# One core, a chain of six graph convolutions: the first layer is worked tile by tile, from SBUF, in the stage that makes the adjacency

### What does this kernel compute?

```python
seg = dst * R + edge_types                                # R = 5
msg = h[src]
sums = segment_sum(msg, seg, num_segments=N_NODES * R).reshape(N_NODES, R, -1)
cnt = segment_sum(ones, seg, num_segments=N_NODES * R).reshape(N_NODES, R, 1)
mean = sums / maximum(cnt, 1.0)
h = einsum('nrd,rde->ne', mean, W) + h @ root + bias      # with relu after the first two of three
```

### What does the change do?

One program, `adjacency_and_first_layer`, takes the place of `build_adjacency` and of the first `conv_layer`. In pass `t` TensorE counts tile `t` in 16 units of 8 matmuls (4 banks of PSUM instead of 8, two units in flight), and between the units it multiplies tile `t-1`, from the SBUF buffer that the counts were moved to, with the features: 250 matmuls of 128 columns, where a group of the old layer had 250 of 512 columns. ScalarE moves all of PSUM's counts, VectorE adds the types into `total` from the same buffer, and the rest of tile `t-2` (weights, relu, root product) is done in between. `adj` and `sum_adj` are still stored for the later layers. The counts of edges by type move from GpSimd to VectorE, and the lists are turned per tile, in two halves.

```diff
-        parts = [sb("parts0", [P, T, 2, D], HF)]
+        parts = [sb(f"parts{i}", [P, T, 2, D], HF) for i in range(2)]
...
             prologue(nc, A, locals())
-            if upto >= 1:
-                build_adjacency(nc, locals())
-        parts.append(sb("parts1", [P, T, 2, D], HF))
+            overflow_edges(nc, locals(), 0, R, False, rcnt, w_rel[:, 0:R])
+            adjacency_and_first_layer(nc, locals())
...
-            dict(rels=R, stream=adj, scale=rcnt, w=w_rel[:, 0:R], root=w_root[:, 1], bias=bias_0[:, 1], make_sum=True),
...
+def adjacency_and_first_layer(nc, m):
...
         hot_low = sb("hot_low_b", [P, 2, P, OH], HF)
         hot_code = sb("hot_code_b", [P, 2, C, OH], HF)
         batch = sb("batch", [P, 2, 2, C, NB], HF)
...
+        total = sb("total", [P, 2, 2, T, NB], HF)
+        sums = [sb(f"sums_b{i}", [P, P], FP) for i in range(2)]
+        acc, h, h_t = sb("acc_b", [P, D], FP), sb("h_b", [P, 1, D], FP), sb("h_t_b", [P, P], FP)
+        of_rel = batch[:, 1].rearrange("p h c n -> p (h c n)")[:, 0:R * T * KB].rearrange("p (r t k) -> p r t k", r=R, t=T)
...
+        def halves(t):
+            return 1 if isinstance(t, int) and t == T - 1 else 2
+        def units(t):
+            return [(k, v, h_) for k in range(2) for v in range(EIGHTS) for h_ in range(halves(t))]
+        def places(t):
+            return 6 if isinstance(t, int) and t >= T else len(units(t))
...
+        def units_before(t):
+            return t * (4 * EIGHTS)
         with programs(nc) as block:
...
+                def make_hot(t, k, to, codes, n):
+                    wait(dve, used, units_before(t) + (k - 1) * 2 * EIGHTS)
+                    dve.tensor_tensor(to[:, k], count_to[:, 0:n, :],
+                                      codes[:, bass.ds(t, 1), k * OH:k * OH + OH].broadcast_to([P, n, OH]),
                                       ALU.is_equal).then_inc(hot, 1)
...
+                def count():
+                    for r in range(R):
+                        v(dve.tensor_scalar(of_rel[:, r], rel_v[:, :, :], float(r + 1), None, ALU.is_equal))
...
+                def sum_relation(t, e, r):
+                    n = halves(t)
+                    to = total[:, e, 0:n]
+                    of = lambda q: batch[:, e, 0:n, q * T:(q + 1) * T, :]
+                    if r == 1:
+                        wait(dve, evicted, units_before(t) + len(units(t)))
+                        wait(dve, total_out[e], (t - e) * 16)
+                        dve.tensor_tensor(to, of(0), of(1), ALU.add).then_inc(summed, 1)
+                    else:
+                        dve.wait_ge(summed, t * (R - 1) + (r - 1))
+                        dve.tensor_tensor(to, to, of(r), ALU.add).then_inc(summed, 1)
+                def add(t, r):
+                    dve.wait_ge(weighed, t * R + (r + 1))
+                    if r:
+                        dve.wait_ge(acc_done, t * R + r)
+                    else:
+                        wait(dve, h_done, t)
+                    dve.scalar_tensor_tensor(acc[:, :], psum[6][:, 0:D], rcnt[:, bass.ds(t, 1), r],
+                                             acc[:, :] if r else base[:, bass.ds(t, 1), :].rearrange("p o d -> p (o d)"),
+                                             ALU.mult, ALU.add).then_inc(acc_done, 1)
+                def end_tile(t):
+                    dve.wait_ge(acc_done, t * R + R)
+                    wait(dve, turned, t)
+                    wait(dve, parted, t * 2)
+                    dve.tensor_scalar(h[:, 0, :], acc[:, :], 0.0, None, ALU.max).then_inc(h_done, 1)
+                    dve.wait_ge(h_done, t + 1)
...
+                def add_base(t):
+                    dve.wait_ge(based, t + 1)
+                    dve.tensor_tensor(base[:, bass.ds(t, 1), :].rearrange("p o d -> p (o d)"), psum[7][:, D:2 * D], bias, ALU.add) \
+                        .then_inc(base_added, 1)
+                def one_pass(t, e):
+                    here = has(t, 0)
+                    if here:
+                        make_hot(t, 1, hot_low, low_t, P)
+                    if has(t, 2):
+                        add(t - 2, R - 1)
+                        end_tile(t - 2)
+                    if here:
+                        make_hot(t, 1, hot_code, code_t, C)
+                    if isinstance(t, int) and t == 0:
+                        count()
+                    behind = has(t, 1)
+                    if behind:
+                        sum_relation(t - 1, 1 - e, 1)
+                        add(t - 1, 0)
+                        sum_relation(t - 1, 1 - e, 2)
+                    if has(t, -1):
+                        make_hot(t + 1, 0, hot_low, low_t, P)
+                    if has(t, 2):
+                        add_base(t - 2)
+                    if behind:
+                        add(t - 1, 1)
+                        sum_relation(t - 1, 1 - e, 3)
+                        add(t - 1, 2)
+                    if has(t, -1):
+                        make_hot(t + 1, 0, hot_code, code_t, C)
+                    if behind:
+                        sum_relation(t - 1, 1 - e, 4)
+                        add(t - 1, 3)
                 make_hot(0, 0, hot_low, low_t, P)
                 make_hot(0, 0, hot_code, code_t, C)
...
+                def evict(t, e, x):
+                    k, v, half = units(t)[x]
+                    if x == 0:
+                        if isinstance(t, int) and t == 1:
+                            act.wait_ge(counted, 1)
+                        wait(act, store[e], (t - e) * 16)
+                        if has(t, 2):
+                            act.wait_ge(summed, (t - 1) * (R - 1))
+                    act.wait_ge(used, units_before(t) + (x + 1))
+                    at = k * OH + v * 8
+                    act.activation(batch[:, e, half, :, at:at + 8],
+                                   banks[:, half * 1024:half * 1024 + 1024].rearrange("p (n c) -> p c n", c=P)[:, 0:C, :],
+                                   ACT.Copy).then_inc(evicted, 1)
+                def copy_sums(t, r, s):
+                    n = halves(t) * NB
+                    act.wait_ge(aggregated, t * R + (r + 1))
+                    wait(act, weighed, t * R + (r - 1))
+                    act.activation(sums[s][:, 0:n], psum[4 + s][:, 0:n], ACT.Copy, scale=m["unscales"][:, 0:1]) \
+                        .then_inc(sums_copied, 1)
...
+                def count(t, x):
+                    k, v, half = units(t)[x]
+                    if (v, half) == (0, 0):
+                        pe.wait_ge(hot, t * 4 + (k * 2 + 2))
+                    wait(pe, evicted, units_before(t) + ((x - 1) if halves(t) == 2 else x or -1))
+                    rows = slice(half * KB, half * KB + KB)
+                    for n in range(8):
+                        i = v * 8 + n
+                        last = pe.matmul(banks[:, half * 1024 + n * P:half * 1024 + n * P + C], hot_low[rows, k, :, i],
+                                         hot_code[rows, k, :, i], start=True, stop=True)
+                    last.then_inc(used, 1)
+                def aggregate(t, e, a, b):
+                    n = halves(t)
+                    if a == 0:
+                        pe.wait_ge(evicted, units_before(t) + len(units(t)))
+                    for at in range(a, b):
+                        r, tile, part = at // MATMULS, at % MATMULS // 2, at % 2
+                        s = (e + r) % 2
+                        if at % MATMULS == 0:
+                            wait(pe, sums_copied, t * R + (r - 1))
+                        one = pe.matmul(psum[4 + s][:, 0:n * NB].rearrange("p (h n) -> p h n", n=NB), now[:, tile, part, :],
+                                        batch[:, e, 0:n, r * T + tile, :], start=at % MATMULS == 0, stop=at % MATMULS == MATMULS - 1)
+                        if at % MATMULS == MATMULS - 1:
+                            one.then_inc(aggregated, 1)
+                def weigh(t, r, s):
+                    pe.wait_ge(sums_copied, t * R + (r + 1))
+                    wait(pe, acc_done, t * R + r)
+                    pe.matmul(psum[6][:, 0:D], sums[s][:, :], w[:, r, :], start=True, stop=True).then_inc(weighed, 1)
+                def turn(t):
+                    pe.wait_ge(h_done, t + 1)
+                    wait(pe, base_added, t)
+                    pe.transpose(psum[7][:, 0:P], h[:, 0, :], ident[:, :]).then_inc(turned, 1)
+                def root_product(t):
+                    pe.wait_ge(h_copied, t + 1)
+                    pe.matmul(psum[7][:, D:2 * D], h_t[:, :], root, start=True, stop=True).then_inc(based, 1)
+                def one_pass(t, e):
+                    weighs, n = due(t, 2), places(t)
+                    for x in range(n):
+                        if has(t, 0):
+                            count(t, x)
+                        if x and has(t, 1):
+                            aggregate(t - 1, 1 - e, (x - 1) * R * MATMULS // (n - 1), x * R * MATMULS // (n - 1))
+                        if has(t, 2):
```

(198 more changed lines are left out.)

109 lines of the change are left out of this document (28 added, 81 removed).

### What did one profiled run look like?

One profiled execution on the slowest core, in us unless ns is written; L12 is line 12 of the kernel. 1 busy time (PEld: TensorE's weight loads), 2 busy tenths in 40 slices (PEclk: granted clock), 3 DMA queues, 4 the chain that ended last, 5 costly groups with the idle time before them and its releaser, 6 DMA issues. The chain is left out here.

```text
span 3346.0 us, 42982 instructions
## 1 busy us (share of the span) xinstructions
PE 1832.6 (55%) x12048; PEld 1011.5 (30%) x12048; DVE 2012.4 (60%) x9226; ACT 740.6 (22%) x1618; POOL 1109.9 (33%) x1136
## 2 busy tenths in 40 slices
PE   1699997999889998999968788000000000000000
PEld 1456554555535554555544344000000000000000
DVE  7787774576534442111135323278888888888886
ACT  1477771000000000001001101022222222222322
POOL 6720000000000002300000004677777777777751
PEclk8555557999989999999979799555555555555555
DMA  3255668999698885988678257322222222222210
GB/s 105 100 245 250 264 264 309 334 332 316 226 319 275 274 274 169 338 273 276 222 232 258 96 184 256 87 55 54 55 55 54 55 55 54 55 55 54 52 39 15
DMA packets 332359, 584.28 MB, mean 175 GB/s; under 512 B 29680, under 2 KB 303406, under 8 KB 325782
## 3 DMA queue, kind: packets, MB, share of 16 engines
q1 hardware_dynamic: 289094, 489.50, 42.2%
q0 software_dynamic: 39168, 90.90, 10.5%
q10 hardware_dynamic: 3920, 2.03, 0.2%
HBM read 454.84 MB, written 127.54 MB: 174 GB/s over the span
## 5 line engine op out<-in xcount | busy, mean ns | idle before, releaser
L1176 PE MATMUL bank<-l_slot,parts 128*128 128x512 f16 (+1 forms) x6300 | 1244.7, 357 | 61.9 <-DMA l_slot<-adj 43.3
L1559 POOL DMA_INDIRECT g_ring<-table,g_source x764 | 726.2, 950 | 261.4 <-issue 235.3
L1176 PEld LDWEIGHTS bank<-l_slot,parts 128*128 128x128 f16 x6300 | 556.6, 99 | 679.8 <-DMA l_slot<-adj 44.6
L753 PE MATMUL bank<-b_hot_code_b,b_hot_low_b 64*128 64x125 f16 x3136 | 380.3, 403 | 40.5 <-ACT b_batch L664 18.0
L1300 DVE SCALAR_TENSOR_TENSOR l_acc<-bank,rcnt,l_acc 128x128 f32<-128x128 f32 x300 | 85.4, 345 | 494.4 <-PE bank L1187 494.2
L1216 ACT ACTIVATE l_sums<-bank,unscales 128x512 f32<-128x512 f32 (+1 forms) x126 | 79.9, 634 | 1313.9 <-PE bank L1176 1313.9
L664 ACT ACTIVATE b_batch<-bank 128x1000 f16<-128x1000 f32 x316 | 295.7, 1002 | 123.8 <-PE bank L753 123.6
L1621 ACT ACTIVATE parts<-g_ring,g_c 128x128 f32<-128x128 f32 x764 | 227.4, 386 | 410.9 <-DVE g_c L1779 410.9
L753 PEld LDWEIGHTS bank<-b_hot_code_b,b_hot_low_b 64*128 64x128 f16 x3136 | 238.6, 148 | 182.0 <-ACT b_batch L664 69.6
L1795 DVE SCALAR_TENSOR_TENSOR bank<-bank,g_ab,parts 128x128 f32<-128x128 f32 x876 | 242.7, 352 | 54.8 <-ACT parts L1621 51.1
L1397 POOL DMA_DIRECT2D sum_adj<-l_total x14 | 11.9, 853 | 721.6 <-DVE l_total L1290 721.6
(11 more groups left out here) (279 smaller groups left out, 2036.2 us busy)
## 6 DMA issues: line engine op xcount, KB each, us to landing
l_slot<-adj SPq DMA_DIRECT2D x90, 1664.0 KB, 7.5
l_slot<-adj SPq DMA_DIRECT2D x90, 1536.0 KB, 6.9
adj<-b_batch SPq DMA_DIRECT2D x49, 2000.0 KB, 6.2
l_slot<-sum_adj SPq DMA_DIRECT2D x18, 1664.0 KB, 8.6
l_slot<-sum_adj SPq DMA_DIRECT2D x18, 1536.0 KB, 8.6
g_ring<-table,g_source POOLq DMA_INDIRECT x764, 2.6
sum_adj<-l_total POOLq DMA_DIRECT2D x6, 1664.0 KB, 8.5
l_column<-sum_adj SPq DMA_DIRECT2D x6, 1664.0 KB, 11.8
```

Source lines behind the costliest of these rows:

```text
L753: last = pe.matmul(area(v, j)[:, n * P:n * P + C], hot_low[rows, k % 2, :, i], hot_code[rows, k % 2, :, i], start=True, stop=True)
L1176: one = pe.matmul(bank, now[:, a, part, :], slot[hb % slots][:, 0:n, (a - a0) * NB:(a - a0 + 1) * NB], start=(k == 0 and a == 0 and part = ...
L1559: pool.indirect_dma_start(l.ring[:, k, t, :], None, table, bass.IndirectOffsetOnAxis(l.source[:, k, t:t + 1], 0)) \
```

### How fast was the old version?

| what | value |
|---|---|
| median of 3 runs | 3346.07 us |
| the profiled execution, and its span | 3347.6 us, 3346.0 us |
| mean granted TensorE clock over the span | 0.719 |
| adjacency: first one-hot starts, last count matmul starts | 110.2 us, 521.3 us |
| first layer: first and last addition into `total` start | 547.1 us, 918.0 us |
| TensorE from 920 to 930 us | 0.82 us busy |
| TensorE over the span | 1832.6 us busy, 55% |
| VectorE over the span | 2012.4 us busy, 60% |

### What did the forecast say?

TensorE bounded both old stages; per new tile it needs 24 us, put at 25.5 for VectorE's waits. 24 passes, 612 us, plus 38 us make 650 in place of 811 us, so 3185 us, range 3120 to 3290.

### Faster or slower?

The edit cost 23.0% of the run time.

The kernel takes 4118.35 us (median of 4 runs, 4116.02 to 4119.26) against 3346.35 us before: a ratio of 1.230, 95% interval 1.228 to 1.233. It is 772 us slower; 3185 us was forecast.

A forecast was written before the change was run, and what follows sets the result against it.

The forecast's parts named there:

- 128 counts at half of 118 ns, 7.6 us a tile: TensorE's count matmuls in the new stage: 128 per tile at half of 118 ns, at the full clock, 7.6 us.
- The clock rises once full-array products stand between the counts: New stage: full-array products between counts lift TensorE's clock from 0.50 to full, as within 5 us in the old layer.
- the strongest way to the other side: Half-array counts hold the clock at 0.50: tile 46 us, stage 1180 us, kernel 3715 us; slower kernel given 0.10.
- Products of 128 columns, a quarter of the time of those of 512: Adjacency-feature products per tile: 250 of 128 columns, each a quarter of 222 ns, 13.9 us; extra weight loading looks cheap.
- ScalarE and VectorE do not bound the stage: Per tile of the new stage ScalarE takes 18 us and VectorE 20 us, beside 24 us of TensorE; neither bounds alone.
- 25.5 us a tile: Time per tile of the new stage: TensorE's 24 us, put at 25.5 because VectorE waits in order for both others.
- Reading `adj` back hardly mattered: The first layer's reading back of adj goes, but the layer hardly waited for it; no saving was given.

The follow-up runs named there:

- run 246: Not a run's label: in "with products after each run 246 ns", run means eight counts of one half; a count took 246 ns in the changed kernel, 4118.35 us.

### Why was the prediction wrong?

The forecast was 3185 us, 161 us less than before; the kernel got 772 us slower. Two kinds of matmul fill the stage: counts (64 rows by 125 columns, they make the adjacency) and products (128 rows by 128 columns, adjacency with features). The main cause of the 772 us is the count. It reads its operands from elements 64 bytes apart, and a count starts about 225 ns after its neighbour on the same half of the array, at a granted clock of 0.50 and of 0.89 alike. Before the change the two halves ran side by side, which made it 119 ns a count; the change gives TensorE eight counts of one half and then products on all rows, so that nothing runs beside them, and it became 240 ns. With only the operands read side by side (which counts other pairs) the changed kernel took 3319 us in place of 4118 us; with the halves in turns again, which also doubles the length of the runs of products, it took 3514 us.

- **"128 counts at half of 118 ns, 7.6 us a tile."** This is the step that failed. The prediction had 118 ns a count from the old adjacency at the half clock, and halved it for the full clock. But 118 ns were half of a pair that takes about 225 to 240 ns, and the pair does not speed up: 16 counts in turns took 2.01 us where the granted clock was 0.89, and half of 3.81 us at 0.50. In the changed kernel 16 units of 1.97 us make 31.5 us a tile. Over the stage the counts went from 380 to 751 us of TensorE's time, 371 us more.
- **The clock rises once full-array products stand between the counts.** It did not: the granted clock stayed at 0.50, with TensorE 94% busy, and the products went from 341 to 702 us, another 361 us; the fp32 products with the weights went with them, from 34 to 90 us. (These busy times overlap in part at the changes from one kind to the other, so they add up to more than the 736 us by which TensorE's busy time grew.) The prediction named this as the strongest way to the other side, with 3715 us, and gave a slower kernel a chance of 0.10; but it left the counts at 118 ns there, and the measured time is 403 us beyond. The clock followed the counts: with only their operands closed up it was 0.90, and the products fell to 418 us; with the halves in turns and runs of 33 products it was 0.89, and they fell to 427 us. With the order of the halves kept and the products in runs of 50 it was 0.68, and the kernel took 4022 us. Which property of the mixture sets the clock was not settled.
- **A busy engine does not mean the full clock.** The rows of the old adjacency already showed it: TensorE 95% busy between 200 and 400 us, at a clock of 0.50. The Trainium skill ("TensorE: Matmul & The Clock Gate", Part 1) ties the clock to how busy TensorE has been. If the busy share of the profile is taken for that, the rule gives the full clock here, and this trace disagrees with 0.50; whether the chip counts something else as busy, no run shows.
- **Products of 128 columns, a quarter of the time of those of 512.** Right: 107 ns each at the half clock and 56 ns at the full one, a quarter of 222 ns, though the weights are loaded four times as often.
- **ScalarE and VectorE do not bound the stage.** Right: 428 and 477 us busy in 1597 us, 17 and 19 us a tile where 18 and 20 us were forecast. The 25.5 us a tile that were forecast became 65.7 us (131.4 us from one turn of TensorE's loop, two tiles, to the next): 31.5 us of counts, about 27 us of products, 4 us of the standing still below, and the weights, the root product and the changes between the kinds.
- **Reading `adj` back hardly mattered.** Right as far as the traces go: in the old first layer TensorE waited 32 us for it in all. Now 99 MB less are moved over the kernel (485 in place of 584), about one reading of `adj`, which is 49 stores of 2000 KB and so about 100 MB and not the 80 MB given for the kernel before. DMA is no more of a limit than it was.
- **A term that was missing.** At each turn of its loop, every two tiles, TensorE stands still twice, about 2 and 6 us, for no releaser that the trace shows ("issue"), 80 us over the stage; the old adjacency stage had 3 us of it. In the changed kernel with the operands side by side it is 92 us, and that kernel stays 134 us above the forecast. One such turn in TensorE's timeline of the changed kernel:

```profile
457.57 0.63 PE L836 MATMUL bank<-b_hot_code_b,b_hot_low_b 64*128 64x125 f16 x2 [1.75 <-issue]
464.33 2.47 PE L836 MATMUL bank<-b_hot_code_b,b_hot_low_b 64*128 64x125 f16 x14 [6.13 <-issue]
```

The trace has one thing beside it. The DMA queue of the kind "instruction" moved 48 packets of 16 KB in the kernel before and 142 in the changed one (packets, MB, share of 16 engines; before, then after):

```profile
q8 instruction: 48, 0.79, 0.1%
q8 instruction: 142, 2.33, 0.2%
```

In the old adjacency none came between 190 and 520 us; in the new stage nine come at every turn of the loop. Of those at the turn shown, one lands at 455.9 us and one at 462.9 us, 1.6 and 1.4 us before the two matmuls above start. This points to the loading of TensorE's program at the turn; that is argued from the times alone, and no run tried it.

That the halves overlap only where nothing on all rows lies between follows from three runs. In turns a count took 119 ns; in runs of eight without products, in the kernel before, 153 ns (that kernel slowed by only 76 us); with products after each run 246 ns. The Trainium skill ("TensorEngine Tiling (Array Packing)", Key Properties) says that tiles of the array work independently, but that a change of the tiling mode drains the engine. The traces fit that: from a unit's last count to the first product 317 ns pass, where 225 ns lie between counts and 107 ns between products. They do not show what the engine does in this time.

### What carries over to other kernels?

Before a matmul's time is scaled by the clock, look at the spacing of its neighbours on the same rows. Here 128 columns of a product took 107 ns at the half clock and 56 ns at the full one, while 125 columns of a count took 225 ns at both: something other than the columns set it, and the clock did not help. Small matmuls on different rows of the array may be hiding each other's slowness; in this kernel, full-array work between them took that away. Ask first how the operands lie: here the layout of two one-hot tables was worth 799 us in the new structure and 61 us in the old. These are times of kernels that count other pairs; a kernel that writes its one-hot operands side by side and counts right was not built.

### What did the runs show of the hardware?

A matmul of 64 rows by 125 columns with weights and data read 64 bytes apart started about 225 ns after its neighbour on the same half, at a granted clock of 0.50 and of 0.89 alike; read side by side, about 106 ns at 0.50 and 57 to 59 ns at 0.90. The Trainium skill ("SBUF — State Buffer", Door 1: The DMA port swizzle, the note on cachelines) says that accesses that go to a new 16-byte line each pay a penalty. The runs agree: with 64 bytes between elements each is in another line, and closing them up took the spacing from 225 to 106 ns at the same clock. No other spacing was tried, so the size of a line does not come out of them, and the two operands were closed up together, so their shares are not known.
